# Ternary weight quantisation moved to the transposed layout, in twelve chunks, with the weights loaded in six pieces

## The chip, the cores and the metric

The program runs on the 8 NeuronCores of one Trainium2 chip. Every core gets its own batch entry (512 rows of 256) and a copy of all weights, and the cores exchange nothing. A core has TensorE (PE: matmuls), VectorE (DVE), ScalarE (ACT), GpSimd (POOL) and SyncE (SP, which here only issues DMAs); each works through its own list of instructions, and they wait for each other by semaphores. The metric is the device time of the slowest core in microseconds.

## What is computed

Per batch entry: layer norm, 32-head attention (head size 8) with a relative position bias, a residual, a layer norm and a gated feed-forward whose weights are quantised to three levels. Softmax needs each row's maximum.

```python
x = x + attn(_layernorm(x), wq, wk, wv, wo, rel_pos)   # softmax(q k^T / sqrt(8) + bias) v, then @ wo.T
x = x + ffn(_layernorm(x), w_gate_up, w_proj)
def ternary_quant(w_fp32, g=64):       # groups of 64 along a weight's row
    w = w_fp32.astype(bfloat16)
    w_g = w.reshape(-1, g)
    scale = clip(mean(abs(w_g), axis=-1, keepdims=True), 1e-08, None)
    q = clip(round(w_g / scale), -1, 1)
    w_hat = (q * scale).reshape(w.shape)
    return w + stop_gradient(w_hat - w)
gu = x @ ternary_quant(w_gate_up).T    # w_gate_up [2048, 256]
h = silu(gate) * up ; hn = rms_norm(h)
out = hn @ ternary_quant(w_proj).T     # w_proj [256, 1024]
```

## The kernel before

Heads go in 16 **units** u of two heads, two units to a group g. A unit needs two passes of score matmuls. The first gives the row maxima: eight **tiles** (u, i), each one matmul of 128 x 512 (`scores`, L858) into one of three score banks, from which VectorE adds the bias and takes the maxima (`maxima`, L754). The three banks go round in the order of `TURNS`, so TensorE may write turn n only when turn n - 3 has been read (`bank_free`). After the eighth tile GpSimd splits the maxima into three bf16 parts (`split_max`, four operations of 128 x 8, L731 to L734), TensorE transposes them (`max_T`, the turn "max"), ScalarE copies them out (`copy_max`, L780), and an SP DMA (L668) puts them into the rows of `q_op` that the second pass reads.

The second pass has four key blocks kt per unit: `shifted` (L878, two matmuls), `near` (L887, eight small matmuls of bias), the exponentials on ScalarE (L808), and per group and kt `values` (L908). `shifted` (u, kt) waits until the exponentials of (u, kt - 1) are done.

TensorE's and ScalarE's lists come from one table, `TENSOR_ORDER`: 64 steps of one shifted and one near, with tiles put between them by `AHEAD` (16 tiles ahead of the first step, so units 0 and 1 are read before it). GpSimd and VectorE go unit by unit.

The quantisation is spread over the attention in 8 chunks b of 128 x 768, in the weights' own layout, where a group of 64 lies along the free dimension of one partition. ScalarE makes absolute values and signs (`magnitudes`, L305 and L306) at places `MAGS_AT` of the table; for b >= 2 it waits there for `hat_ready` of chunk b - 2, as the buffers are two. VectorE sums groups, scales and compares (`scales`, L313 to L331) in eight pieces between the tiles of the units in `SCALES_AT`. GpSimd does five operations of 128 x 768 (`hat`, L710 to L723), at most three (`POOL_PIECES`) after each `split_max`. TensorE transposes the results in six turns "hat" (`weights_T`, L850: 48 transposes), and ScalarE copies them to `w_guT` and `w_pT` (`copy_hat`). The weights come in three DMAs of 1 MB: the first from ScalarE's queue at the start, the other two and `wo` from GpSimd's, after it waits for the operands of group 1 and ahead of `split_max(0)`.

Of the kernel before, what the change touches and what calls it, by code (L numbers as in the profile page):

```python
# [268 lines left out]
def g3(a):  # L269
    return a.rearrange("p (g e) -> p g e", e=QG)  # L270


def col(a):
    return a.unsqueeze(2).broadcast_to([P, a.shape[1], QG])


def raw_chunk(d, b):
    return d["w_raw"][:, CHUNK * b:CHUNK * b + CHUNK, :].rearrange("p n d -> p (n d)")


def raw_landed(eng, d, b):

    for part in range(3):
        if CHUNK * b + CHUNK > GU_TILES // 2 * part:
            eng.wait_ge(d["raw_in"][part], 16)


def quantisation(nc, d, sb, sem):

# [8 lines left out]
    hat_ready = d["hat_ready"] = sem("hat_ready")

    def magnitudes(act, b):  # L300
        raw_landed(act, d, b)
# [3 lines left out]
        nc.scalar.activation(w_abs[:, b % 2], raw_chunk(d, b), ACT.Abs).then_inc(signs_ready, 1)  # L305
        nc.scalar.activation(w_sgn[:, b % 2], raw_chunk(d, b), ACT.Sign).then_inc(signs_ready, 1)  # L306

    def scales(dve, chain, b, piece):

        if piece < CHUNK:  # L310
            groups = slice(NQ // CHUNK * piece, NQ // CHUNK * (piece + 1))
            dve.wait_ge(signs_ready, 2 * b + 1)
            d["scale_mark"] = chain.mark(nc.vector.tensor_reduce(w_sum[:, groups], g3(w_abs[:, b % 2])[:, groups],  # L313
                                                                 AX.X, ALU.add))
        elif piece == CHUNK:
            chain.landed(d["scale_mark"])
            if b >= 2:
                dve.wait_ge(hat_ready, b - 1)
            d["scale_mark"] = chain.mark(nc.vector.tensor_scalar(w_scale[:, b % 2], w_sum[:], 1.0 / QG, 1e-8,
                                                                 ALU.mult, ALU.max))  # L320
        elif piece == CHUNK + 1:
            chain.landed(d["scale_mark"])
            d["scale_mark"] = chain.mark(nc.vector.tensor_scalar(w_edge[:], w_scale[:, b % 2], 0.5 + 2.0 ** -9, None,
                                                                 ALU.mult))
        else:
            n = piece - CHUNK - 2
            groups = slice(NQ // CHUNK * n, NQ // CHUNK * (n + 1))
            chain.landed(d["scale_mark"])

            dve.wait_ge(signs_ready, 2 * b + 2)  # L330
            nc.vector.tensor_tensor(g3(w_big[:, b % 2])[:, groups], g3(w_abs[:, b % 2])[:, groups],  # L331
                                    col(w_edge[:, groups]), ALU.is_gt).then_inc(d["scale_ready"], 1)
# [4 lines left out]
def project_qkv(nc, d, sb, sem, x, wqk_t, wv_t, wo_t, rel_x, w_gu, w_p, eyes, fixed):
# [53 lines left out]
    def load_gate_up(eng, half):  # L391
        eng.dma_start(d["w_raw"][:, GU_TILES // 2 * half:GU_TILES // 2 * (half + 1), :],
                      w_gu[FF * half:FF * half + FF, :].rearrange("(t p) d -> p t d", p=P)
                      ).then_inc(d["raw_in"][half], 16)
# [924 lines left out]
```

## Time and profile before

| | |
|---|---|
| median of 3 runs | 229.88 us (229.46 to 230.15) |
| the profiled execution | 228.8 us, its slowest core spans 227.0 us |
| spans of the eight cores | 224.0 to 227.0 us |
| busy, of the span | PE 82%, DVE 68%, ACT 49%, POOL 41% |
| DVE L754 (tiles) | 128 x 703 ns, 86.9 us |

The span is from the first to the last instruction of the slowest core (core 2, which all rows below are of unless they say otherwise); the time outside it is 1.8 us. A busy share is a mean over stages with different limits, so what counts is who waits for whom in a stage.

### The profile page before, as it was taken

Reading aid. Unit: us, or ns where it says so; the run is one execution under the profiler, and the core shown is the slowest. Engines: PE = TensorE matmul, PEld = TensorE weight load, DVE = VectorE, ACT = ScalarE, POOL = GpSimd, SP = SyncE. Lnnn points to the kernel's source line nnn. Section 1 sums busy time; section 2 is a strip of 40 time slices with the busy share of each in tenths; the row PEclk is TensorE's granted clock in tenths of the full one; section 3 lists DMA queues with packets and bytes.
Section 4 is the critical chain, followed back from the end, with each engine's and each line's share of the span. In section 5 each row is a group of like instructions: output and inputs, shape, how many; then the busy total and the mean of one; then the engine's idle time right before and its main releaser. Section 6 shows DMA issues by size and latency. Waiting matters only on the chain.

```text
span 227.0 us, 3989 instructions; the slowest of 8 cores (224.0 to 227.0 us)
## 1 busy us (share of the span) xinstructions
PE 187.2 (82%) x1392; PEld 78.7 (35%) x1392; DVE 154.5 (68%) x440; ACT 112.0 (49%) x173; POOL 94.0 (41%) x147
## 2 busy tenths in 40 slices
PE   2589576459896879989995799999699967999993
PEld 0454411012121223323231133333112234888882
DVE  2857499729599998999899377777800379722321
ACT  3023350012645658868874375857458752353430
POOL 3505006190954979398919486100100002433341
PEclk9999955555599999999999699999679999999999
DMA  6972442942400130040130040100201000000101
GB/s 117 291 57 59 151 142 38 326 161 73 171 1 1 56 113 14 3 149 30 49 121 12 0 150 28 50 24 0 69 5 48 26 1 0 3 0 0 49 1 46
DMA packets 8929, 14.94 MB, mean 66 GB/s; under 512 B 1380, under 2 KB 5581, under 8 KB 8909
## 3 DMA queue, kind: packets, MB, share of 16 engines
q1 hardware_dynamic: 6445, 10.37, 15.7%
q0 software_dynamic: 624, 2.36, 3.5%
q10 hardware_dynamic: 1840, 1.96, 2.9%
q8 instruction: 11, 0.18, 0.3%
q14 instruction: 9, 0.07, 0.1%
HBM read 10.65 MB, written 3.93 MB: 64 GB/s over the span
## 4 chain that ended last, share of the span: by engine, by line
PE 48%; DVE 19%; POOL 9%; DMA 9%; ACT 6%; issue 5%; SPq 3%; ACTq 0%; POOLq 0%; DVEq 0%
DVE ps L754 9%; PE ps L878 9%; PE ps L908 9%; PE ps L858 8%; PE ps L1209 6%; PE ps L1222 5%; PE ps L887 4%; DMA q_op<-max_rows 4%; DMA eyes<-in_eyes 3%; ACT probs L808 2%; DMA k_op<-parts_scr 2%; PE ps L597 2%; SPq L253 2%; POOL w_dif L721 1%; POOL w_big L715 1%
## 5 line engine op out<-in xcount | busy, mean ns | idle before, releaser
L754 DVE CUSTOM_DVE_ANT_0 ps<-ps,toep 128x512 f32<-128x512 f32 x128 | 86.9, 703 | 20.3 <-PE ps L858 19.6
L808 ACT ACTIVATE probs<-ps 128x1024 f32<-128x1024 f32 x64 | 65.0, 1023 | 43.4 <-PE ps L887 43.1
L858 PE MATMUL ps<-k_op,q_op 72*128 72x512 bf16 x128 | 53.8, 439 | 4.5 <-DVE row_max L754 3.8
L878 PE MATMUL ps<-q_op,k_op 123*128 123x512 bf16 x128 | 42.1, 413 | 7.2 <-DMA q_op<-max_rows 5.8
L908 PE MATMUL ps<-probs,v_st 128*16 128x512 f32 x256 | 36.5, 636 | 0.4 <-ACT probs L808 0.4
L858 PEld LDWEIGHTS ps<-k_op,q_op 72*128 72x128 bf16 x128 | 12.6, 101 | 49.2 <-DVE row_max L754 33.4
L887 PE MATMUL ps<-near_t,hot 96*32 96x160 bf16 (+2 forms) x512 | 21.7, 243 | 0.0
L715 POOL TENSOR_TENSOR w_big<-w_big,w_sgn 128x768 bf16<-128x768 bf16 x8 | 13.1, 1642 | 14.9 <-DVE w_big L331 14.9
L754 DVE DVE_READ_ACCUMULATOR2_ANT row_max<- 128x1 f32 x128 | 18.0, 141 | 0.0
L1039 DVE RECIPROCAL sums_T<-sums_T 96x128 f32<-96x128 f32 (+1 forms) x5 | 7.1, 1424 | 15.8 <-DMA sums_T<-ctx_scr 15.8
L878 PEld LDWEIGHTS ps<-q_op,k_op 123*128 123x128 bf16 x128 | 10.3, 100 | 21.2 <-issue 9.6
L887 PEld LDWEIGHTS ps<-near_t,hot 96*32 96x32 bf16 x512 | 8.0, 96 | 27.7 <-issue 27.6
L1081 DVE TENSOR_TENSOR probs<-probs,ps 128x256 f32<-128x256 f32 x16 | 6.7, 420 | 15.3 <-PE ps L1209 13.7
L1209 PE MATMUL ps<-xnT,w_guT 128*128 128x256 f16 x128 | 16.4, 273 | 0.7 <-ACT xnT L1132 0.7
L731 POOL CAST max_parts<-row_max 128x8 bf16<-128x8 f32 x16 | 3.3, 204 | 32.8 <-DVE row_max L754 23.9
L1222 PE MATMUL ps<-w_pT,probs 128*128 128x256 f32 x64 | 16.7, 383 | 0.0
L1008 POOL TENSOR_TENSOR rstd<-var_eps,consts 128x1 f32<-128x1 f32 x4 | 2.4, 605 | 31.5 <-DVE var_eps L1060 31.5
L331 DVE TENSOR_TENSOR w_big<-w_abs,w_edge 128x256 bf16<-128x256 bf16 x24 | 14.5, 603 | 0.0
L1027 POOL TENSOR_TENSOR probs<-probs 128x256 f32<-128x256 f32 x12 | 8.7, 725 | 13.1 <-ACT probs L1150 13.1
L1139 ACT ACTIVATE probs<-ps 128x256 f32<-128x256 f32 x16 | 6.2, 384 | 15.5 <-PE ps L1209 15.5
L1209 PEld LDWEIGHTS ps<-xnT,w_guT 128*128 128x128 bf16 x128 | 12.4, 98 | 3.8 <-ACT xnT L1132 0.8
L721 POOL TENSOR_TENSOR w_dif<-w_big,w_bf 128x768 bf16<-128x768 bf16 x8 | 13.2, 1644 | 0.6
(112 smaller groups left out, 228.8 us busy)
## 6 DMA issues: line engine op xcount, KB each, us to landing
q_op<-parts_scr SPq DMA_DIRECT2D x24, 96.0 KB
k_op<-parts_scr SPq DMA_DIRECT2D x21, 96.0 KB
ctx_scr<-ctx_sb SPq DMA_DIRECT2D x7, 256.0 KB, 2.0
parts_scr<-split SPq DMA_DIRECT2D x3, 384.0 KB, 4.5
w_raw<-in_w_gu ACTq DMA_DIRECT2D x1, 1024.0 KB, 10.3
w_raw<-in_w_gu POOLq DMA_DIRECT2D x1, 1024.0 KB, 8.8
w_raw<-in_w_p POOLq DMA_DIRECT2D x1, 1024.0 KB, 11.0
wqk<-in_wqk_t SPq DMA_DIRECT2D x1, 512.0 KB, 7.0
```

Of the source, the lines that this page charges most:

```text
L331: nc.vector.tensor_tensor(g3(w_big[:, b % 2])[:, groups], g3(w_abs[:, b % 2])[:, groups], col(w_edge[:, groups]), ALU.is_gt).then_inc(d["s ...
L715: chain.link(nc.gpsimd.tensor_tensor(w_big[:, b % 2], w_big[:, b % 2], w_sgn[:, b % 2], ALU.mult))
L721: chain.link(nc.gpsimd.tensor_tensor(w_dif[:], w_big[:, b % 2], w_bf[:, b % 2], ALU.subtract))
L754: nc.vector.tensor_tensor_reduce(out=ps[:, bank, :], in0=ps[:, bank, :], in1=toep[:, P * qt:P * qt + S][:, ::-1], scale=1.0, scalar=-3.0e3 ...
L808: nc.scalar.activation(probs[:, kt % 2, 2 * pair:2 * pair + 2, :], ps[:, bank:bank + 2, :], ACT.Exp).then_inc(exp_done, 1)
L858: nc.tensor.matmul(ps[:, bank_of("tile", u, i), :], q_op[0:QK_ROWS, head, P * qt:P * qt + P], k_op[0:QK_ROWS, head, :], start=True, stop=T ...
L878: last = nc.tensor.matmul(ps[:, SHIFT_BANK + 2 * pair + s, :], k_op[0:ALL_ROWS, head, P * kt:P * kt + P], q_op[0:ALL_ROWS, head, :], start ...
L887: last = nc.tensor.matmul(ps[32 * j:32 * j + 32, SHIFT_BANK + 2 * (u % 2) + s, lo:hi], hot[:], near_t[:, off:off + hi - lo], start=False, ...
L908: last = nc.tensor.matmul(ps[32 * h:32 * h + VW, CTX_BANK, :], v_st[:, kt, GH * g + h, :], probs[:, kt % 2, h, :], start=(kt == 0), stop=( ...
L1027: nc.gpsimd.tensor_tensor(sq_sum, sq_sum, squares[n % 2], ALU.add).then_inc(sq_added, 1)
L1209: last = nc.tensor.matmul(ps[:, banks[n % 2], 0:HALF_S], w_guT[:, i % C, first:first + P], x_T[:, i, cols], start=(i == 0), stop=(i == 2 * ...
L1222: last = nc.tensor.matmul(ps[:, DOWN[half][v], 0:D], hidden_T[n % 3][:, P * v:P * v + P], w_pT[:, j, :], start=(j == 0), stop=(j == NF - 1 ...
```

## The change

The host hands over both weights transposed, and they are quantised where they will be used, so nothing is transposed on the chip. A group of 64 now lies across 64 partitions. Twelve chunks b of 128 x 512 replace eight of 128 x 768. Per chunk: ScalarE's absolute values and signs (`magnitudes`, after: L295, L296), at tile (2 + b, 3) of the table; one matmul with a matrix of ones in two 64 x 64 blocks (`group_sums`, the new turn "sum" ahead of tile (3 + b, 2)), which puts a group's sum on all its partitions; on VectorE a scale from the bank (`scales`) and a comparison (`over_half`, two SBUF inputs), ahead of and behind that tile's maxima; on GpSimd four operations of 128 x 512 (`difference`, `signed`) after `split_max(3 + b)`, the last of which writes `w_guT` or `w_pT`. The six weight DMAs of 0.5 MB are issued by GpSimd after `split_max` of units 1 to 6, and `wo` after that of unit 7; the 1 MB DMA of ScalarE's queue is gone, and so is GpSimd's wait for group 1's operands. ScalarE still waits at `magnitudes(b)` for `hat_ready` of chunk b - 2. Three memsets build the ones. TensorE waits for all twelve chunks ahead of the feed-forward.

```diff
-SCALES_AT = {1: 0, 2: 1, 4: 2, 5: 3, 7: 4, 8: 5, 10: 6, 11: 7}
-MAGS_AT = {(0, 4): 0, (1, 1): 1, (3, 2): 2, (4, 4): 3, (6, 2): 4, (7, 4): 5, (9, 2): 6, (10, 4): 7}
-HAT_AT = {(6, 2): 0, (8, 2): 1, (9, 4): 2, (12, 2): 3, (14, 0): 4, (15, 2): 5}
-POOL_PIECES = 3
+MAGS_AT = {(2 + b, 3): b for b in range(STEPS)}
+SUM_AT = {(3 + b, 2): b for b in range(STEPS)}
+RAW_AFTER = {1 + n: n for n in range(RAWS)}
...
     def magnitudes(act, b):
-        raw_landed(act, d, b)
+        act.wait_ge(d["raw_in"][b // RAW_STEPS], 16)
 
         if b >= 2:
             act.wait_ge(hat_ready, b - 1)
...
+    def group_sums(pe, b, bank):
+        pe.wait_ge(signs_ready, 2 * b + 1)
+        nc.tensor.matmul(ps[:, bank, :], d["grp_ones"][:], w_abs[:, b % 2], start=True, stop=True
+                         ).then_inc(sums_done, 1)
+
+    def scales(dve, b, bank):
+        dve.wait_ge(sums_done, b + 1)
+        if b >= 2:
+            dve.wait_ge(hat_ready, b - 1)
+        nc.vector.tensor_scalar(w_scale[:, b % 2], ps[:, bank, :], 1.0 / QG, 1e-8, ALU.mult, ALU.max
+                                ).then_inc(scale_ready, 1)
+
+    def over_half(dve, b):
+        dve.wait_ge(scale_ready, b + 1)
+        nc.vector.scalar_tensor_tensor(out=w_over[:, b % 2], in0=w_scale[:, b % 2], scalar=0.5 + 2.0 ** -9,
+                                       in1=w_abs[:, b % 2], op0=ALU.mult, op1=ALU.is_lt).then_inc(over_ready, 1)
+
+    def difference(chain, b):
+        chain.eng.wait_ge(scale_ready, b + 1)
+        chain.link(nc.gpsimd.tensor_tensor(w_dif[:], w_scale[:, b % 2], w_abs[:, b % 2], ALU.subtract))
+        chain.link(nc.gpsimd.tensor_tensor(w_dif[:], w_abs[:, b % 2], w_dif[:], ALU.add))
+
+    def signed(chain, b):
+        chain.eng.wait_ge(over_ready, b + 1)
+        chain.eng.wait_ge(signs_ready, 2 * b + 2)
+        chain.link(nc.gpsimd.tensor_tensor(w_dif[:], w_dif[:], w_over[:, b % 2], ALU.mult))
+        nc.gpsimd.tensor_tensor(result(b), w_dif[:], w_sgn[:, b % 2], ALU.mult).then_inc(hat_ready, 1)
...
-        pool.wait_ge(d["ops_in"][1], 16 * LOADS)
-        load_gate_up(pool, 1)
-        pool.dma_start(d["w_raw"][:, GU_TILES:W_TILES, :].rearrange("p (c t) d -> p c (t d)", c=C),
-                       w_p.rearrange("(c p) f -> p c f", p=P)).then_inc(d["raw_in"][2], 16)
-        pool.dma_start(d["wo"][:], wo_t.rearrange("(c p) n -> p c n", p=P)).then_inc(d["wo_in"], 16)
...
-        act.wait_ge(ext_ready, 1)
-        load_gate_up(act, 0)
...
-            for _ in range(POOL_PIECES if u else 0):
-                if done < 4 * STEPS:
-                    hat(*divmod(done, 4))
-                    done += 1
+            if u in RAW_AFTER:
+                d["load_raw"](pool, RAW_AFTER[u])
+            if u == max(RAW_AFTER) + 1:
+                d["load_wo"](pool)
+            for b in range(STEPS):
+                if sum_u[b] == u:
+                    quantise["difference"](chain, b)
+                if sum_u[b] == u:
+                    quantise["signed"](chain, b)
```

On GpSimd, before, between `split_max(5)` and `split_max(6)` (L731 to L734 are `split_max`):

```order
L731 CAST max_parts<-row_max 128x8 [waits maxT_done,s_maxed]
L732 TENSOR_TENSOR max_rest<-row_max,max_parts 128x8 [waits pool_own]
L733 CAST max_parts<-max_rest 128x8 [waits pool_own]
L734 TENSOR_TENSOR max_parts<-max_rest,max_parts 128x8 [waits pool_own]
L715 TENSOR_TENSOR w_big<-w_big,w_sgn 128x768 [waits scale_ready]
L717 TENSOR_TENSOR w_big<-w_big,w_scale 128x768 [waits pool_own]
L710 CAST w_bf<-w_raw 128x768 [waits raw_in1,hat_ready,raw_in0,pool_own]
L721 TENSOR_TENSOR w_dif<-w_big,w_bf 128x768 [waits pool_own]
```

And now, between `split_max(5)` (L697 to L700) and `split_max(6)`:

```order
L697 CAST max_parts<-row_max 128x8 [waits maxT_done,s_maxed]
L698 TENSOR_TENSOR max_rest<-row_max,max_parts 128x8 [waits pool_own]
L699 CAST max_parts<-max_rest 128x8 [waits pool_own]
L700 TENSOR_TENSOR max_parts<-max_rest,max_parts 128x8 [waits pool_own]
L393 DMA w_raw<-in_w_p 128x4x256
L317 TENSOR_TENSOR w_dif<-w_scale,w_abs 128x512 [waits scale_ready]
L318 TENSOR_TENSOR w_dif<-w_abs,w_dif 128x512 [waits pool_own]
L323 TENSOR_TENSOR w_dif<-w_dif,w_over 128x512 [waits signs_ready,over_ready,pool_own]
L324 TENSOR_TENSOR w_guT<-w_dif,w_sgn 128x512 [waits pool_own]
```

A whole chunk, from difference to `hat_ready`, now stands behind one `split_max` with a DMA issue ahead of it; before, its pieces lay across two or three units.

On ScalarE, now, where `magnitudes(4)` stands, in the row of tile (6, 3) (L768 are exponentials, L752 is `copy_max`):

```order
L768 ACTIVATE probs<-ps 128x1024 [waits st_done]
L295 ACTIVATE w_abs<-w_raw 128x512 [waits hat_ready,raw_in2]
L296 ACTIVATE w_sgn<-w_raw 128x512
L768 ACTIVATE probs<-ps 128x1024 [waits pv_done,st_done]
L752 CAST max_rows<-ps 24x128 [waits max_in1,maxT_done]
```

The exponentials of (2, 2) stand behind the wait for `hat_ready` of chunk 2, which GpSimd makes after `split_max(5)`; ten places of the list have this form. On TensorE, now, in the step behind (L808 is a tile, L828 is `shifted`, L858 `values`):

```order
L858 MATMUL ps<-probs,v_st 16x512 [waits exp_done]
L858 MATMUL ps<-probs,v_st 16x512 x3
L808 MATMUL ps<-k_op,q_op 128x512 [waits s_maxed]
L828 MATMUL ps<-q_op,k_op 128x512 [waits exp_done]
L828 MATMUL ps<-q_op,k_op 128x512
L808 MATMUL ps<-k_op,q_op 128x512 [waits s_maxed]
```

This is values (1, 1), tile (6, 6), shifted (2, 3), tile (6, 7), and unit 7 has the same pattern: the unit's eighth tile stands behind the `shifted` that waits for the exponentials behind `magnitudes`. In units 4, 5 and from 8 on the eighth tile stands ahead of it. The parts and places of the tiles and `shifted` in the list are otherwise as before.

## Rows read from the trace of the kernel before

**Rows 1.** The page: span; a DMA's size and us to landing.
```profile
span 227.0 us, 3989 instructions; the slowest of 8 cores (224.0 to 227.0 us)
...
ctx_scr<-ctx_sb SPq DMA_DIRECT2D x7, 256.0 KB, 2.0
```

**Rows 2.** The chain that ended last, 29 to 49 us: start, us, what.
```profile
29.67 4.94 DMA k_op<-parts_scr
...
35.23 1.11 POOL w_raw L392
...
37.05 0.72 POOL wo L472
...
39.76 8.05 DMA q_op<-max_rows
...
47.94 1.01 PE ps L878 x2
```

**Rows 3.** Timeline of VectorE: maxima of tiles (0,0), (0,7), (3,7), (15,7); start, us.
```profile
31.64 0.64 DVE L754 CUSTOM_DVE_ANT_0 ps<-ps,toep 128x512 f32<-128x512 f32 x1
...
36.09 0.73 DVE L754 CUSTOM_DVE_ANT_0 ps<-ps,toep 128x512 f32<-128x512 f32 x1
...
64.26 0.74 DVE L754 CUSTOM_DVE_ANT_0 ps<-ps,toep 128x512 f32<-128x512 f32 x1
...
159.21 0.70 DVE L754 CUSTOM_DVE_ANT_0 ps<-ps,toep 128x512 f32<-128x512 f32 x1 [0.68 <-PE ps L858]
```

**Rows 4.** Groups: line, engine, tile, count, busy us, mean ns, idle before.
```profile
L723 POOL TENSOR_TENSOR w_all<-w_bf,w_dif 128x768 bf16<-128x768 bf16 x8 | 13.2, 1652 | 0.4
...
L305 ACT ACTIVATE w_abs<-w_raw 128x768 bf16<-128x768 f32 x8 | 6.7, 842 | 5.1 <-POOL w_all L723 5.1
...
L542 DVE SCALAR_TENSOR_TENSOR rest<-ps,gains,split 128x512 f32<-128x512 f32 x4 | 3.0, 750 | 6.4 <-ACT split L571 6.4
```

**Rows 5.** Timeline of GpSimd: split_max of unit 1, then pieces of a chunk.
```profile
44.10 0.27 POOL L731 CAST max_parts<-row_max 128x8 bf16<-128x8 f32 x1 [5.08 <-DVE row_max L754]
...
45.14 1.63 POOL L715 TENSOR_TENSOR w_big<-w_big,w_sgn 128x768 bf16<-128x768 bf16 x1
```

**Rows 6.** Timeline of ScalarE behind a wait for GpSimd's last piece.
```profile
70.49 0.84 ACT L305 ACTIVATE w_abs<-w_raw 128x768 bf16<-128x768 f32 x1 [3.73 <-POOL w_all L723]
71.24 0.83 ACT L306 ACTIVATE w_sgn<-w_raw 128x768 bf16<-128x768 f32 x1
...
72.12 1.91 ACT L808 ACTIVATE probs<-ps 128x1024 f32<-128x1024 f32 x2
```

**Rows 7.** Timeline of VectorE and GpSimd running side by side, 78 to 83 us.
```profile
78.41 1.63 POOL L721 TENSOR_TENSOR w_dif<-w_big,w_bf 128x768 bf16<-128x768 bf16 x1
...
78.88 1.45 DVE L331 TENSOR_TENSOR w_big<-w_abs,w_edge 128x256 bf16<-128x256 bf16 x1
...
80.12 1.70 POOL L723 TENSOR_TENSOR w_all<-w_bf,w_dif 128x768 bf16<-128x768 bf16 x1
...
82.64 0.41 DVE L331 TENSOR_TENSOR w_big<-w_abs,w_edge 128x256 bf16<-128x256 bf16 x1
```

**Rows 8.** Windows: us; busy (count) of PE, PEld, DVE, ACT, POOL; clock, DMA share, GB/s.
```profile
38.00:48.00 10.00, 2.93 (x7) 0.73 (x8) 5.98 (x21) 0.26 (x1) 4.38 (x10) 0.50 0.88 264
122.00:126.00 4.00, 0.31 (x1) 0.01 (x1) 3.04 (x9) 1.02 (x1) 3.57 (x8) 1.00 0.00 0
126.00:131.00 5.00, 4.95 (x33) 1.37 (x34) 2.24 (x7) 1.87 (x4) 1.64 (x2) 0.66 0.07 27
```

**Rows 9.** Timeline of GpSimd: first operation of split_max in units 14 and 15.
```profile
152.72 0.19 POOL L731 CAST max_parts<-row_max 128x8 bf16<-128x8 f32 x1 [6.33 <-DVE row_max L754]
...
160.03 0.19 POOL L731 CAST max_parts<-row_max 128x8 bf16<-128x8 f32 x1 [6.31 <-DVE row_max L754]
```

**Rows 10.** Timeline of ScalarE: first exponentials on core 0 and on core 2.
```profile
45.83 1.02 ACT L808 ACTIVATE probs<-ps 128x1024 f32<-128x1024 f32 x1 [7.78 <-PE ps L887]
...
50.24 1.02 ACT L808 ACTIVATE probs<-ps 128x1024 f32<-128x1024 f32 x1 [10.51 <-PE ps L887]
```

More of the change, by code:

```diff
@@ L211, in build @@
         d["parts_out"] = [sem(f"parts_out{g}") for g in range(NG)]
-        d["raw_in"] = [sem("raw_in0"), sem("raw_in1"), sem("raw_in2")]
-        d["magnitudes"], d["scales"] = quantisation(nc, d, sb, sem)
+        d["raw_in"] = [sem(f"raw_in{n}") for n in range(RAWS)]
+        quantise = quantisation(nc, d, sb, sem)
         projections = project_qkv(nc, d, sb, sem, x, wqk_t, wv_t, wo_t, rel_x, w_gu, w_p, eyes, fixed)
-        d["sync_later"] = projections["sync_later"]
-        layers = attention(nc, d, sb, sem, out)
+        for name in ("sync_later", "load_raw", "load_wo"):
+            d[name] = projections[name]
+        layers = attention(nc, d, sb, sem, out, quantise)
         with nc.Block() as block:
@@ L266, in load_keys @@
                       ).then_inc(d["ops_in"][g % SLOTS], 16)
[L269 to L285, printed above, removed]
 def quantisation(nc, d, sb, sem):
+    ps, w_raw = d["ps"], d["w_raw"]
@@ L303, in magnitudes @@
         if b >= 2:
             act.wait_ge(hat_ready, b - 1)
[L305 to L332, printed above, removed]
@@ L389, in project_qkv, with load_raw @@
     STATIC = slice(BASE, P)
[L391 to L394, printed above, removed]
+    def load_raw(eng, n):
+        steps = d["w_raw"][:, RAW_STEPS * n:RAW_STEPS * n + RAW_STEPS, :]
+        if n < GU_STEPS // RAW_STEPS:
+            src = w_gu[:, WB * n:WB * n + WB].rearrange("(c p) f -> p c f", p=P)
+        else:
+            rows = RAW_STEPS * WB // D * P
+            first = rows * (n - GU_STEPS // RAW_STEPS)
+            steps = steps.rearrange("p b (j o) -> p (b j) o", o=D)
+            src = w_p[first:first + rows, :].rearrange("(j p) o -> p j o", p=P)
+        eng.dma_start(steps, src).then_inc(d["raw_in"][n], 16)
     def parts_to_dram(sp, g, count):
@@ L843, in bank_free @@
             else:
[L844 to L852 removed]
+                pe.wait_ge(d["scale_ready"], n + 1)
         def scores(u, i):
@@ L913, in tensor @@
         pe.wait_ge(d["ids_ready"], 1)
-        steps = {"tile": scores, "max": lambda u, _: max_T(u), "hat": lambda n, _: weights_T(n),
+        steps = {"tile": scores, "max": lambda u, _: max_T(u), "sum": lambda n, _: quantise["group_sums"](pe, n, bank_of("sum", n, 0)),
                  "shifted": shifted, "near": near, "values": values, "project_v": project_v}
         for kind, n, i in TENSOR_ORDER:
-            if kind in ("tile", "max", "hat"):
+            if kind in ("tile", "max", "sum"):
                 bank_free(TURN_OF[kind, n, i])
```

122 lines of the change are left out of this document (46 added, 76 removed).

## The prediction

> **What bounds the kernel now.** I read the chain of waits first, then the groups, then the timelines engine by engine. Two things bound the stretch from 28 to 183 us. The first is the start of the attention. The chain goes through the operands of group 1, which GpSimd waits for until 34.6, then through its three DMA issues (35.23 to 37.77), `split_max(0)`, and an SP DMA of 6 KB that takes 8.05 us to land; the first `shifted` starts at 47.94 [rows 2]. In that stretch the DMA engines are 0.88 busy at 264 GB/s, TensorE works 2.93 of 10 us and its granted clock is 0.50, the lower level, 1.2 GHz [rows 8]: the 6 KB queue behind the 2.25 MB that GpSimd had just asked for. The second is a ring of engines: TensorE's tiles wait for VectorE's banks, the turns "max" for GpSimd, `shifted` for ScalarE's exponentials. From the maxima of tile (3,7), over at 65.0, to those of (15,7), over at 159.9, the twelve units take 94.9 us [rows 3], 7.9 each; the last ones, with no quantisation left, take 7.31 [rows 9] and are TensorE's own.
>
> **The start.** Maxima of tile (0,7) start at 36.09 [rows 3] and are over at 36.8. From 37.8, where GpSimd is free now, to the DMA's start at 39.76 are 2.0 us [rows 2]; so that DMA now starts at about 38.8. What it takes without the 2.25 MB is bounded by 2.0 us (256 KB in quiet stretches [rows 1]) and 8.05 (if the queue isn't the reason); I take 2, so 40.8. TensorE must also issue sixteen tiles first. VectorE reads a tile every 0.64 us (31.64 to 36.09 for seven [rows 3]) and has no sums between them any more, so (1,7) is written at about 41.2. `shifted` (0,0): **41.2 instead of 47.94, -6.7 us**.
>
> The first raw DMA now leaves at about 44.4, behind `split_max(1)` (36.8, eight tiles and a pause of 0.6 for the turn "max", 1.1 of splitting, 0.7 of issue). `magnitudes(0)` stands ahead of the second exponentials, which would start near 47.3. Landing takes 2 to 8 us (a 1 MB load without much else is not in these rows); with 4, ScalarE is 2 us late there, and as TensorE's steps are slow at the lower clock, most of that is absorbed: +0.2, at most +4. The stretch from the first `shifted` to (3,7) stays 17.1 us [rows 2, 3] by this, since the lower clock sets it.
>
> **Costs of the parts.** VectorE: eight tiles x 0.64; `scales` and `over_half` cost at most 0.75 each by the nearest row, a 128 x 512 with one PSUM and one SBUF input [rows 4], 0.62 beside the 0.14 of overlap. `over_half` reads two SBUF tensors while GpSimd works. A comparison of that kind took 1.45 and not 0.41 us while GpSimd's `w_dif` ran, until that was over, and GpSimd's next operation took 1.70, not 1.65 [rows 4, 7]. So I add 0.6 (half a GpSimd operation; bounds 0 and 1.2) on VectorE and 0.3 (0 to 0.7) on GpSimd. A unit on VectorE: 5.1 + 1.2 + 0.6 = 7.0 us, under TensorE's 7.3. TensorE: 48 transposes out, twelve matmuls in, both about 3 us in all: nothing.
>
> The Trainium skill (SBUF, "Who interferes with whom") says that a VectorE instruction with two SBUF inputs and a GpSimd one that reads SBUF exclude each other for the whole instruction. Rows 7 agree for VectorE; by the rule GpSimd would lose the full 0.7 us per chunk, and the sum below would be some 2 us higher.
>
> GpSimd: 128 x 768 takes 1.65 [rows 4], a third less is 1.10, and with a fixed part like that of the small ones 1.15; pitch 1.22 (0.07 between two). Four: 3 x 1.22 + 1.15 = 4.8, plus 0.3. `split_max` is 1.04 from its first to the next operation, 0.06 behind the maxima [rows 5]. A DMA issue is 0.72 [rows 2] + 0.05, in units 3 to 7.
>
> **The wait that this makes.** Chunk b - 2 is finished by GpSimd behind `split_max(b + 1)`, and ScalarE stands at `magnitudes(b)`, ahead of exponentials, until it is. So from the last maxima of a unit to the end of those exponentials: 0.1 + 1.0 + 4.8 + 0.3 = 6.2 on GpSimd, then two ScalarE operations at two thirds of 0.75 pitch [rows 6], 1.1 with the semaphore, then 1.07 of exponentials [rows 10]: **8.4 us, and 9.2 where a DMA issue stands in it.** That wait exists before the change too (5.1 us in all, two times [rows 4], one of 3.73 [rows 6]), where the pieces of a chunk were already half done. What is late next: the `shifted` behind the exponentials, then every tile behind it, VectorE, and the next `split_max`.
>
> Count from the maxima of (3,7), in us. Unit 4 is VectorE's: 7.0. Unit 5: `copy_max(3)` stands behind `magnitudes(2)` and frees the bank of tile (5,0): 7.0 + 1.1 + 0.3 = 8.4, read from 8.8, then 7.0: 15.8. Units 6 and 7: the eighth tile stands behind the waiting `shifted`, so the loop is closed: 9.2 + 0.43 of the first matmuls + 0.42 + 0.7 of tile and maxima = 10.75 each: 26.5, 37.3. Unit 8: VectorE's again, 44.3. From here the eighth tile is ahead of the waiting `shifted`. From that `shifted` to the next eighth maxima a unit takes 8.2 (the rest of a unit of 7.3, tile and maxima), and the `shifted` may start at the eighth maxima of the unit before its own + 8.4 (9.2 once more). Unit 9: 37.3 + 9.2 + 8.2 = 54.7. Two units on share one 8.4 and one 8.2, with TensorE's own pace in between: 10 to 14 end at 62.0, 71.3, 78.6, 87.9, 95.2. Unit 15: 7.3, so **102.5 us against 94.9: +7.5**.
>
> **The sum.** -6.7 + 0.2 + 7.5 = +1.0 on core 2. This core was the last to begin: first exponentials at 45.83 on the earliest core, 50.24 on core 2 [rows 10], and the gain at the start is smaller where the DMA took less. The slowest core afterwards begins with less advantage: +0.5. Against the profiled execution's 228.8 (span 227.0 and 1.8 around it) that is 230.3; the median of the runs shown, 229.88, lies 1.1 above that execution, so **231.3 us**. Nothing changes behind 160 us: the last chunk is done a unit before the attention ends.
>
> **The rivals.**
> - **The gain at the start stays, the wait doesn't close (faster).** If the way from the maxima to the exponentials is under 5.7 us, units 6 and 7 are TensorE's own (7.3 - 1.55), and under about 6.5 no `shifted` waits. Then twelve units take 88 us and the time is 229.9 - 6.7 + 0.5 - 7 = 217. With 7.5 us of it (GpSimd's operations nearer 1.0, no mutual waits), half of the waiting goes: about 226. For it: the two waits before cost little [rows 4]. Against: GpSimd's rows leave 6.2 us for its part alone. Chance 0.30, nearly all of it for the milder form.
> - **TensorE's clock (slower).** In 122 to 126 us TensorE hardly worked and in 126 to 131 the granted clock was 0.66 with TensorE busy for 4.95 of 5 us [rows 8]; at the upper level that work is some 3.3 us, so such a fall costs about 1.7. TensorE pauses before `shifted` of units 6, 7 and 8 for up to 3 us here. Two to four falls: 235 to 238. It decides where a pause is as long as the one in those rows. Chance 0.17.
> - **The start doesn't gain (the change doesn't do this part).** If the 6 KB take 8 us for another reason, or the first raw load lands late and holds ScalarE, at most 2 us are won: 236. Against it stands the DMA share of 0.88 [rows 8]. Chance 0.10.
> - **The forecast,** 229.5 to 233.5: chance 0.43.
>
> **How the numbers follow.** The likeliest case gives 231.3. The range takes in the milder faster case, the clock and the lost start: 225.5 to 237. A measurement of this kernel tells about 0.3%, 0.7 us. Faster: 0.30 and 0.05 of the forecast's lower edge, 0.35. Same (229.2 to 230.6): 0.14 of the forecast. Slower: the rest, 0.51.
>
> **What would show it.** Right: the 6 KB DMA of unit 0 lands in 2 to 3 us and the first `shifted` starts near 41; ScalarE's waits at its absolute values go to GpSimd's last operation, ten of them, some 2 to 4 us each; units 6 and 7 take over 10 us from one `split_max` to the next, the later ones a little over 8. Wrong: four GpSimd operations in under 4 us; absolute values that wait for nothing; a first `shifted` still at 45 or later; or granted clocks of 0.5 between 60 and 160 us in more places than before. The forecast is most sensitive to the way from the maxima to the exponentials, as 1 us on it is about 2 on each closed pair of units.

## The result, and the profile after

| | before | after |
|---|---|---|
| median of 4 runs each, same chip | 230.01 us (229.46 to 230.62) | **238.84 us** (237.19 to 240.22) |
| ratio, with its 95% interval | | **1.036** (1.027 to 1.046) |
| profiled execution, span of its slowest core | 228.8, 227.0 (core 2) | 237.19, 235.3 (core 4) |

The forecast was 231.3 with a range up to 237.0: the change is slower, as thought, but by 8.8 us and not by 1.4. In some executions the cores of one die run at a lower clock and the time is some per cent longer: the ratios leave these executions out, and so do the medians given for the experiments, of which three are left with one execution.

The page of the changed kernel, core 4 (the second and third parts are tenths of busy time in 40 slices of 5.9 us, then the chain):

```profile
PE 193.4 (82%) x1345; PEld 77.8 (33%) x1356; DVE 153.2 (65%) x400; ACT 106.5 (45%) x171; POOL 97.5 (41%) x162
...
PEclk9999775556995695999799999999859999999998
...
PE 43%; POOL 17%; DVE 16%; ACT 8%; DMA 8%; issue 6%; ACTq 1%; POOLq 0%; DVEq 0%
```

GpSimd holds 17% of the chain that ended last. Between 65 and 118 us the granted clock falls three times (slices 13 and 14, 16, 20). Three places tell where the time is, the counterparts of [rows 2, 3]: SP's first transfer of maxima and the first `shifted`, then the eighth maxima of units 3 and 15.

```profile
37.67 0.81 SPq L654 DMA_DIRECT2D q_op<-max_rows  x1
```

```profile
39.80 1.06 PE L828 MATMUL ps<-q_op,k_op 123*128 123x512 bf16 x2
```

```profile
58.13 0.73 DVE L727 CUSTOM_DVE_ANT_0 ps<-ps,toep 128x512 f32<-128x512 f32 x1
...
167.67 0.70 DVE L727 CUSTOM_DVE_ANT_0 ps<-ps,toep 128x512 f32<-128x512 f32 x1 [0.68 <-PE ps L808]
```

The 6 KB land 2.1 us after their issue instead of 8.05. Unit 3 is read at 58.9 instead of 65.0, so the start gained 6.1 us. Unit 15 is read at 168.4 instead of 159.9: the twelve units between take **109.5 us instead of 94.9**. Behind that both kernels need 67 us to the end of the span. The loss is all in the twelve units. This compares the slowest cores, 2 before and 4 after; by the median of the eight cores the start gained 3.8 us (62.8 to 58.9) and the twelve units lost 13.1 (95.7 to 108.7).

The groups of the quantisation (line, engine, tile, count, busy us, mean ns, idle before it):

```profile
L323 POOL TENSOR_TENSOR w_dif<-w_dif,w_over 128x512 bf16<-128x512 bf16 x12 | 14.8, 1234 | 0.9
...
L317 POOL TENSOR_TENSOR w_dif<-w_scale,w_abs 128x512 bf16<-128x512 bf16 x12 | 13.9, 1160 | 0.1
L312 DVE SCALAR_TENSOR_TENSOR w_over<-w_scale,w_abs 128x512 bf16<-128x512 bf16 x12 | 13.8, 1152 | 0.0
...
L324 POOL TENSOR_TENSOR w_guT<-w_dif,w_sgn 128x512 bf16<-128x512 bf16 x8 | 10.5, 1317 | 0.6
L295 ACT ACTIVATE w_abs<-w_raw 128x512 bf16<-128x512 f32 x12 | 7.5, 629 | 38.6 <-POOL w_guT L324 27.6 <-POOL w_pT L324 5.7 <-DMA w_raw<-in_w_gu 5.3
```

ScalarE stands at its absolute values for 38.6 us, 33.3 of them for GpSimd, where it was 5.1 before [rows 4]. The chain of waits shows what one such wait starts (start, us, what), from the end of GpSimd's four operations on chunk 0 to those on chunk 2:

```profile
64.72 1.16 POOL w_guT L324
65.96 0.07 ACT w_abs L295
...
66.50 0.61 ACT w_sgn L296
67.11 0.15 ACT max_rows L752
67.28 3.41 DMA q_op<-max_rows
70.74 1.04 PE ps L828 x2
...
72.59 1.71 PE ps L858 x8
...
77.41 0.70 DVE ps L727
...
78.23 0.20 POOL max_parts L697
...
79.99 1.17 POOL w_dif L317
```

From 70.3 to 80.4 us the granted clock is 0.50. This ring passes through every engine once per unit: GpSimd's last operation, ScalarE's two and its copy of the maxima, SP's transfer, `shifted`, eight matmuls of `values` that take 1.71 us at the lower clock, the eighth tile, `split_max`. The windows of units 5, 6, 7, 8 and 9 (us; busy and count of PE, PEld, DVE, ACT, POOL; granted clock, DMA share, GB/s) show both kinds of loss side by side:

```profile
65.60:78.10 12.50, 9.67 (x54) 2.38 (x51) 7.44 (x20) 7.83 (x12) 6.63 (x10) 0.69 0.22 72
78.10:89.60 11.50, 9.07 (x66) 2.31 (x66) 7.38 (x20) 4.45 (x7) 6.46 (x9) 0.80 0.35 103
89.60:100.50 10.90, 9.25 (x68) 2.65 (x68) 7.11 (x20) 5.49 (x9) 6.46 (x9) 0.79 0.16 50
100.50:108.00 7.50, 5.83 (x53) 1.63 (x52) 6.62 (x18) 2.21 (x3) 6.44 (x9) 1.00 0.48 154
108.00:119.30 11.30, 9.57 (x76) 2.72 (x77) 7.33 (x18) 8.51 (x13) 5.35 (x8) 0.85 0.03 11
```

### The profile page after: what moved, and what is told of

It reads as the page before. It is cut to its first block, busy times and chain, and to the rows that moved or that the text cites. A ratio compares the mean times of both kernels' runs of the same rounds, so it can differ in the third digit from the quotient of the medians.

```text
span 235.3 us, 3864 instructions; the slowest of 8 cores (231.0 to 235.3 us)
## 1 busy us (share of the span) xinstructions
PE 193.4 (82%) x1345; PEld 77.8 (33%) x1356; DVE 153.2 (65%) x400; ACT 106.5 (45%) x171; POOL 97.5 (41%) x162
## 3 DMA queue, kind: packets, MB, share of 16 engines
q0 software_dynamic: 944, 3.41, 4.7%
## 4 chain that ended last, share of the span: by engine, by line
PE 43%; POOL 17%; DVE 16%; ACT 8%; DMA 8%; issue 6%; ACTq 1%; POOLq 0%; DVEq 0%
PE ps L828 10%; DVE ps L727 8%; PE ps L858 7%; PE ps L808 6%; PE ps L1159 6%; PE ps L1172 5%; ACT probs L768 4%; DMA q_op<-max_rows 4%; PE ps L837 4%; POOL w_dif L318 3%; POOL w_dif L323 3%; POOL w_dif L317 3%; POOL w_guT L324 3%; DMA eyes<-in_eyes 3%; PE ps L595 2%
## 5 line engine op out<-in xcount | busy, mean ns | idle before, releaser
L727 DVE CUSTOM_DVE_ANT_0 ps<-ps,toep 128x512 f32<-128x512 f32 x128 | 85.9, 712 | 31.1 <-PE ps L808 30.6
L768 ACT ACTIVATE probs<-ps 128x1024 f32<-128x1024 f32 x64 | 64.6, 1017 | 28.3 <-PE ps L837 27.9
L808 PE MATMUL ps<-k_op,q_op 72*128 72x512 bf16 x128 | 55.2, 449 | 3.8 <-DVE row_max L727 2.0
L828 PE MATMUL ps<-q_op,k_op 123*128 123x512 bf16 x128 | 44.4, 433 | 11.2 <-ACT probs L768 8.6
L858 PE MATMUL ps<-probs,v_st 128*16 128x512 f32 x256 | 39.2, 679 | 0.4 <-ACT probs L768 0.4
L697 POOL CAST max_parts<-row_max 128x8 bf16<-128x8 f32 x16 | 3.0, 189 | 68.2 <-DVE row_max L727 68.2
L808 PEld LDWEIGHTS ps<-k_op,q_op 72*128 72x128 bf16 x128 | 12.7, 103 | 52.0 <-DVE row_max L727 29.2
L295 ACT ACTIVATE w_abs<-w_raw 128x512 bf16<-128x512 f32 x12 | 7.5, 629 | 38.6 <-POOL w_guT L324 27.6
L837 PE MATMUL ps<-near_t,hot 96*32 96x160 bf16 (+2 forms) x512 | 22.3, 250 | 0.9 <-issue 0.7
L828 PEld LDWEIGHTS ps<-q_op,k_op 123*128 123x128 bf16 x128 | 10.0, 102 | 27.7 <-ACT probs L768 15.4
L323 POOL TENSOR_TENSOR w_dif<-w_dif,w_over 128x512 bf16<-128x512 bf16 x12 | 14.8, 1234 | 0.9
L318 POOL TENSOR_TENSOR w_dif<-w_abs,w_dif 128x512 bf16<-128x512 bf16 x12 | 14.5, 1209 | 0.9
L977 POOL TENSOR_TENSOR probs<-probs 128x256 f32<-128x256 f32 x12 | 8.7, 724 | 13.1 <-ACT probs L1100 13.1
L317 POOL TENSOR_TENSOR w_dif<-w_scale,w_abs 128x512 bf16<-128x512 bf16 x12 | 13.9, 1160 | 0.1
L312 DVE SCALAR_TENSOR_TENSOR w_over<-w_scale,w_abs 128x512 bf16<-128x512 bf16 x12 | 13.8, 1152 | 0.0
```

The source lines that it names most:

```text
L312: nc.vector.scalar_tensor_tensor(out=w_over[:, b % 2], in0=w_scale[:, b % 2], scalar=0.5 + 2.0 ** -9, in1=w_abs[:, b % 2], op0=ALU.mult, o ...
L317: chain.link(nc.gpsimd.tensor_tensor(w_dif[:], w_scale[:, b % 2], w_abs[:, b % 2], ALU.subtract))
L318: chain.link(nc.gpsimd.tensor_tensor(w_dif[:], w_abs[:, b % 2], w_dif[:], ALU.add))
L323: chain.link(nc.gpsimd.tensor_tensor(w_dif[:], w_dif[:], w_over[:, b % 2], ALU.mult))
L727: nc.vector.tensor_tensor_reduce(out=ps[:, bank, :], in0=ps[:, bank, :], in1=toep[:, P * qt:P * qt + S][:, ::-1], scale=1.0, scalar=-3.0e3 ...
L768: nc.scalar.activation(probs[:, kt % 2, 2 * pair:2 * pair + 2, :], ps[:, bank:bank + 2, :], ACT.Exp).then_inc(exp_done, 1)
```

## The experiments

Two theories stood after the result. **The wait**: nearly all of the loss is ScalarE's wait for GpSimd and what it starts. **The operations**: the new work itself, above all `over_half` and GpSimd's operations beside each other, costs it. "Twelve units" below is the stretch from the maxima of (3,7) to those of (15,7) in the profiled execution: on its slowest core, then the median and the range of all eight, as where the clock falls differs from core to core.

| kernel | us | ratio to before (95%) | twelve units: slowest core; median (range) | `over_half`, mean |
|---|---|---|---|---|
| before | 228.5 to 230.0 | 1 | 94.9; 95.7 (94.9 to 96.6) | |
| the change | 237.71 | 1.036 (1.027 to 1.046) | 109.5; 108.7 (106.2 to 109.8) | 1.15 |
| three buffers | 222.93 (one) | | 95.8; 95.8 (92.6 to 97.0) | 1.29 |
| magnitudes late | 223.30 | 0.979 (0.967 to 0.991) | 97.0; 94.6 (93.8 to 97.0) | 1.25 |
| both | 222.96 | 0.973 (0.963 to 0.984) | 96.5; 96.1 (93.3 to 96.6) | 1.28 |
| PSUM operand, magnitudes early | 233.55 (one) | | 107.0; 103.6 (101.1 to 107.0) | 0.68 |
| late, `over_half` moved, SBUF | 219.94 (one) | | 94.6; 91.2 (90.1 to 94.6) | 1.04 |
| late, `over_half` moved, PSUM | **214.96** | **0.937** (0.927 to 0.947) | 87.4; 85.5 (85.5 to 87.6) | 0.68 |
| the same, all late, three buffers | 214.61 | 0.939 (0.928 to 0.950) | 87.4; 85.3 (85.3 to 87.5) | 0.68 |

**Take the wait away by a third buffer.**

```diff
-    w_abs = sb("w_abs", [P, 2, WB], BF16)        # w_sgn too; all uses b % 3
+    w_abs = sb("w_abs", [P, 3, WB], BF16)
-        if b >= 2:
-            act.wait_ge(hat_ready, b - 1)
+        if b >= 3:
+            act.wait_ge(hat_ready, b - 2)
```

> The changed kernel with three buffers instead of two for absolute values and signs, so that ScalarE waits at chunk b for chunk b - 3 and not b - 2. Ring theory (a chunk's GpSimd work behind split_max holds ScalarE, and so the exponentials): the waits at the absolute values go to zero, units 4 to 14 fall from 7.5 to 12.5 us each to 7.3 to 7.7, and the time from 238.8 to about 220. Port theory (VectorE's comparisons, 1.15 us each beside GpSimd, make the stage VectorE's): units stay near 8.5 and the time stays above 232. Queue theory (loads issued in the attention delay the small DMAs of the maxima): unit 5 keeps its 12 us, the others fall, 224 to 228.

Measured: 222.93 us, some 14 us under the profiled execution of the change. ScalarE waits for GpSimd nowhere any more; its only idle time at `w_abs` is 4.7 us for the first raw load. The twelve units take 95.8 us with the same operations, `over_half` even longer (1.29 us), and on every core less than on any core of the change. The wait and its train are the loss. From unit 9 to unit 14 a unit takes 8.0 us and not the 7.3 to 7.7 expected. The clock is 1.00 in unit 5, but in the next two it is not, with no wait for GpSimd ahead of them (core 7, the same windows):

```profile
65.00:73.00 8.00, 7.01 (x66) 2.23 (x65) 7.27 (x19) 5.23 (x8) 6.61 (x10) 1.00 0.31 107
73.00:82.20 9.20, 7.41 (x65) 2.03 (x58) 7.73 (x20) 4.57 (x7) 6.47 (x9) 0.88 0.44 133
82.20:91.90 9.70, 9.42 (x69) 2.64 (x68) 6.96 (x21) 5.91 (x9) 6.46 (x9) 0.76 0.20 63
```

**Move one wait.** `MAGS_AT` puts chunk 2 at (4, 6) instead of (4, 3), behind `copy_max(3)`; the other eleven stay.

> The changed kernel with the absolute values of chunk 2 alone placed at tile (4,6) instead of (4,3), so that copy_max(3) and its DMA no longer stand behind the wait for chunk 0. If the miss in unit 5 (12.5 us against 8.8 forecast) is copy_max(3) and its 3.4 us DMA behind that wait, unit 5 falls to 8.5 to 9.5 us and the time by 3 to 4 us, to about 235.5. If unit 5 is held by the exponentials behind the same wait or by traffic, it stays above 11 us and the time within 1 us of 238.8.

Measured: 235.16 and 235.43 us, ratio 1.029 (1.014 to 1.044). That is the 235.5 expected, but the intervals don't tell it from the change's 1.036. Unit 5 takes 8.0 to 8.1 us on cores 0 to 3, 6 and 7 of the profiled execution, but units 6, 7 and 8 take 11.0, 11.5 and 10.0 (on core 4 of the change 11.5, 10.8 and 7.5, and unit 9 11.3): the twelve units are 105.6 to 108.7 us. What unit 5 cost too much is gone, and most of the loss stays: with the waits behind it, the ring closes one unit later.

The change's own eight cores hold the same comparison. On cores 1, 2 and 3 unit 5 takes 8.0 us and the twelve units 106.2 to 108.2; on 0, 4, 5 and 7 it takes 12.1 to 12.8 and they take 109.3 to 109.8. ScalarE's wait ahead of it is as long (5.28 and 5.22 us on cores 2 and 4). One thing that differs is which of two transfers is issued first, on core 2 the maxima's by 0.2 us, on core 4 the raw load by 0.5:

```profile
66.13 0.74 SPq L654 DMA_DIRECT2D q_op<-max_rows  x1
66.32 0.75 POOL L393 DMA_DIRECT2D w_raw<-in_w_gu  x1
```

```profile
66.76 0.74 POOL L393 DMA_DIRECT2D w_raw<-in_w_gu  x1
67.02 0.24 ACT L752 CAST max_rows<-ps 24x128 bf16<-24x128 f32 x1
...
70.74 1.04 PE L828 MATMUL ps<-q_op,k_op 123*128 123x512 bf16 x2 [1.04 <-DMA q_op<-max_rows]
```

The other thing is the clock: in unit 5 the granted clock is 0.95 on core 2 and 0.69 on core 4. Core 6 parts the two. Its maxima are issued only 0.1 us ahead of the raw load, their transfer takes 4.1 us, and `shifted` (3,0) waits for it as on core 4, but the clock stays up (0.95), and unit 5 takes 9.7 us:

```profile
68.52 0.75 SPq L654 DMA_DIRECT2D q_op<-max_rows  x1
68.64 0.75 POOL L393 DMA_DIRECT2D w_raw<-in_w_gu  x1
...
72.69 0.61 PE L828 MATMUL ps<-q_op,k_op 123*128 123x512 bf16 x2 [1.57 <-DMA q_op<-max_rows]
```

```profile
67.60:77.30 9.70, 7.67 (x58) 1.85 (x50) 6.77 (x19) 6.27 (x11) 6.50 (x9) 0.95 0.18 58
```

So of the 4.1 to 4.8 us between the cores, the late transfer makes 1.7, and 2.4 to 3.1 come with the fall of the clock. A later kernel (the PSUM operand with early magnitudes) has the same three kinds of cores: unit 5 takes 7.5 us without the late transfer (4 and 7), 9.8 with it at a clock of 1.00 (6), and 11.3 to 12.7 with both (the others). Why the clock fell on some cores and not on core 6 stays open.

**Move all waits.**

```diff
-MAGS_AT = {(2 + b, 3): b for b in range(STEPS)}
+MAGS_AT = {(2 + b, 7 if b >= 2 else 3): b for b in range(STEPS)}
```

> The changed kernel with the absolute values of chunks 2 to 11 at tile (2 + b, 7) instead of (2 + b, 3), buffers as they were. Ring theory: GpSimd has four tiles more (some 3 us), the waits of 2.2 to 5.2 us shrink to under 2, and the time falls by 8 to 14 us, to 225 to 231. Port theory: nothing changes for VectorE, 237 to 239.

Measured: 223.30 us, ratio 0.979 (0.967 to 0.991), faster than before, and below the 225 to 231 expected. ScalarE's work, buffers and order of chunks are those of the change; it only asks four tiles later, when GpSimd is done. Its waits for GpSimd sum to 2.0 us, in place of 33.3. From unit 9 to unit 14 a unit takes 8.0 us. The two cures together give 222.96:

> Three buffers and late magnitudes together. Theory (all of the loss in the change is ScalarE's wait for GpSimd, and the late place already hides it but for 2.0 us in three waits): no waits at the magnitudes, 223-224.5, within 1 us of the late-magnitudes kernel. Rival (the remaining 0.2-1.4 us waits still start a fall of TensorE's clock in units 6 and 7): units 6 and 7 fall from 9.7 to 8.0 and the time to 220-221.

No wait for GpSimd is left, and nothing more is won that the intervals could tell.

**The start alone, in the kernel before.** GpSimd's wait for the operands of group 1 is removed and its three DMAs are issued after `split_max` of units 1, 2 and 3.

> The kernel before, with GpSimd's wait for the operands of group 1 taken out and its three DMAs issued after split_max of units 1, 2 and 3: the start's part of the change alone. If the 6 KB of maxima waited behind the 2.25 MB, the first shifted matmul moves from 43 to 48 us down to 40 or 41 and the time falls by 4 to 6.5 us, to 223.5 to 226. If the DMA is slow for another reason, the first shifted moves by 1 us and the time stays above 228.5.

Measured: 227.43 us against 228.71 of the kernel before on the same chip, ratio 0.997 (0.991 to 1.003): no change, though the first `shifted` starts 3 to 7 us earlier (at 41.35 instead of 46.64 on core 6). The gain is given back. On core 6 `shifted` (1,0) waits for its maxima, whose 6 KB are issued at 45.34, behind a raw load of 1 MB issued at 44.55, and take 6.2 us:

```profile
51.59 1.04 PE L884 MATMUL ps<-q_op,k_op 123*128 123x512 bf16 x2 [1.34 <-DMA q_op<-max_rows]
```

From 60 to 64 us TensorE there works all of the time at a clock of 0.50; the kernel before has 0.90 in the same stretch:

```profile
60.00:64.00 4.00, 4.00 (x27) 1.08 (x29) 3.18 (x12) 1.26 (x2) 1.52 (x6) 0.50 0.01 2
```

```profile
60.00:64.00 4.00, 3.74 (x23) 0.95 (x19) 2.91 (x9) 1.88 (x3) 1.50 (x2) 0.90 0.01 2
```

The maxima of (3,7) are over 1.7 us earlier than before on this core, and those of (15,7) start at 157.88 and 157.95. How much of the 5.3 us is owed to the transfer and how much to the clock isn't settled.

**The loads.** Two variants move the issues of the raw loads; the second is the late-magnitudes kernel with everything one unit later.

> The changed kernel with its six loads of raw weights issued two each behind split_max of units 1, 2 and 3, and wo behind that of unit 4. Theory as predicted (each issue lengthens GpSimd's way by 0.8 us in units 3 to 7, and so the wait): units 6 and 7 fall from 11.5 and 10.8 by 0.8 each, unit 5 stays long (12.5) since its wait came with the early place; total about 236-238, 0 to 2 us below the changed kernel. Rival 1 (the loads disturb the small transfers of maxima, 5.2 and 3.4 us where 2.1 were seen alone): the two loads at unit 1 make the one of unit 1 land later still, 1 to 4 us slower, 240. Rival 2: units 6 and 7 are long for another reason (they are 9.7 without any wait), no change.

> The late-magnitudes kernel with the whole quantisation one unit later: loads behind split_max of units 2 to 7, sums in units 4 to 15. Theory (the 6 KB transfer of maxima of unit 1 waits behind the load of raw weights issued 1 us ahead of it): shifted(1,0) waits 0 to 0.3 us for it instead of 1.1 to 1.9, and TensorE's clock rises 1 to 2 us earlier, total 221.5-223.5. Rival (the transfer is held by the slot's operands or the load of unit 2 hits the next transfer as hard): the stall moves by one unit and the time stays at 224, or grows by up to 2 us because the last chunk is finished later.

Measured: 237.34 and 239.71 us for the first, no change. With the issues out of units 6 and 7, these take 10.2 and 10.0 instead of 11.5 and 10.8 on its slowest core, but unit 8 takes 10.4 instead of 7.5, and the sum of the twelve is 108.6. Unit 5 tells more: here the 256 KB of `wo` are issued beside the transfer of maxima, 0.5 us ahead of it on seven cores, where unit 5 takes 10.2 to 12.6 us, and 0.6 us behind it on core 5, where it takes 8.0. On two of the seven, 1 and 4, `shifted` (3,0) doesn't wait for the transfer, and the 10.3 and 10.2 us go with a granted clock of 0.69 and 0.70. The second gives 226.11, ratio 0.987 (0.982 to 0.992), no better than its base. Its rival fits: the maxima of unit 1 no longer wait, but the first load is now issued only one unit ahead of its use, and ScalarE stands 6.87 us for it at `magnitudes(0)`, at 57.22.

**The wait for the first load.** The change with chunk 0 alone at (2, 7):

> The changed kernel with magnitudes of chunk 0 alone at tile (2, 7) instead of (2, 3). Theory (in the prediction, the first load holds ScalarE for 0.2 us of path): the 5.3 us wait for the load falls to 0-3 us and the first units end up to 1 us earlier, but the later units are paced by the wait for GpSimd; total 238-239.5, no change. Rival (this wait delays the exponentials and with them the rise of TensorE's clock): 2 to 4 us less, 235-237.

Measured: 235.95 and 237.57 us, ratio 1.034 (1.021 to 1.046), which the intervals don't tell from the change's 1.036. Of that wait 1.5 us is gone on the slowest core (3.74 instead of 5.26), and the twelve units take 108.5 us by the median of the cores, against 108.7: as the theory said, though the times alone would allow the rival's 2 us.

**The operations.** With the waits gone, a unit still takes 8.0 us where TensorE works 7.3. `over_half` is the suspect, so it was given one SBUF input instead of two. It compares here with the unrounded, unclamped sum in the bank:

```diff
-        nc.vector.scalar_tensor_tensor(out=w_over[:, b % 2], in0=w_scale[:, b % 2], scalar=0.5 + 2.0 ** -9,
+        nc.vector.scalar_tensor_tensor(out=w_over[:, b % 2], in0=ps[:, bank, :], scalar=(0.5 + 2.0 ** -9) / QG,
...                                    # directly behind scales; the bank is free when over_half is done
-                pe.wait_ge(d["scale_ready"], n + 1)
+                pe.wait_ge(d["over_ready"], n + 1)
```

> The late-magnitudes kernel, with over_half reading the summed bank in PSUM (unclamped and unrounded sum times (0.5+2^-9)/64) instead of w_scale, directly behind scales; one SBUF operand instead of two. Theory (an operation of VectorE with two SBUF operands and one of GpSimd hold each other up): over_half falls from 1.25 us to 0.75 (the nearest row with a PSUM operand, L542, is 0.75), GpSimd's products from 1.37 to 1.15-1.20, units 8 to 14 from 8.0 to about 7.5, and the run from 224.1 to 219-221. Rival 1 (the operation itself costs that much beside any work): over_half stays above 1.1 us and the time within 1 us of 224. Rival 2 (TensorE, busy 7.3 us of each 8.0, sets the unit): over_half falls but units stay at 7.8-8.0, 223-224.

> Control for the PSUM operand: the same kernel (late magnitudes, over_half directly behind scales, bank held until over_half is done), but over_half reads w_scale from SBUF again. Theory (it is the second SBUF operand): over_half 1.2-1.5 us, GpSimd's product beside it 1.48, units near 8.0, 223-226. Rival (the gain came from the new place of over_half, or from the comparison without its own wait): 215-217.

Measured: **214.96 us** with the PSUM operand, ratio 0.937; the control, which has the same order and the same wait for the bank but reads `w_scale`, gives 219.94. The control misses its own expectation of 223 to 226: the new place of `over_half` is worth some 3 us by itself. By the median of the cores the twelve units go from 94.6 (late) over 91.2 (new place) to 85.5 (PSUM operand), on the slowest core from 97.0 over 94.6 to 87.4. In the quiet units 10 to 14 most comes from the place: 8.0, 7.4 and 7.2 us each. The timeline of VectorE and GpSimd, first in the late kernel, then in the one with the PSUM operand:

```profile
120.88 1.15 POOL L318 TENSOR_TENSOR w_dif<-w_abs,w_dif 128x512 bf16<-128x512 bf16 x1
121.10 0.14 DVE L727 DVE_READ_ACCUMULATOR2_ANT row_max<- 128x1 f32 x1
121.10 1.48 DVE L312 SCALAR_TENSOR_TENSOR w_over<-w_scale,w_abs 128x512 bf16<-128x512 bf16 x1
122.11 1.48 POOL L323 TENSOR_TENSOR w_dif<-w_dif,w_over 128x512 bf16<-128x512 bf16 x1
```

```profile
114.30 0.68 DVE L311 SCALAR_TENSOR_TENSOR w_over<-ps,w_abs 128x512 bf16<-128x512 f32 x1
114.69 1.15 POOL L317 TENSOR_TENSOR w_dif<-w_abs,w_dif 128x512 bf16<-128x512 bf16 x1
...
115.92 1.15 POOL L322 TENSOR_TENSOR w_dif<-w_dif,w_over 128x512 bf16<-128x512 bf16 x1
```

And in the control, between them, `over_half` in its new place:

```profile
118.04 0.74 DVE L312 SCALAR_TENSOR_TENSOR w_over<-w_scale,w_abs 128x512 bf16<-128x512 bf16 x1
118.31 1.48 POOL L318 TENSOR_TENSOR w_dif<-w_abs,w_dif 128x512 bf16<-128x512 bf16 x1
```

In the late kernel, with two SBUF inputs, `over_half` starts under GpSimd's operation and ends 0.55 us behind the end of that (122.58 against 122.03), and GpSimd's next one takes 1.48 instead of 1.15. In the control it comes ahead of GpSimd's operation: it takes 0.74, and only GpSimd pays, with 1.48. With one SBUF input neither is longer than alone: all twelve take 0.68, and GpSimd's 1.15. The Trainium skill (SBUF, "Who interferes with whom") says that such an instruction of VectorE and a GpSimd instruction that reads SBUF hold each other up, whichever comes second, and by that the PSUM operand is the cure. The rows agree. They show GpSimd losing 0.33 us, where 0.47 us of `over_half` lie over its operation (122.11 to 122.58). In the kernel without this mutual wait, the lock, TensorE works 7.14 us of every 7.20:

```profile
105.20:112.40 7.20, 7.14 (x73) 2.22 (x66) 6.58 (x19) 5.65 (x9) 5.36 (x8) 1.00 0.39 125
112.40:119.60 7.20, 7.14 (x73) 2.18 (x66) 6.58 (x19) 5.29 (x9) 5.35 (x8) 1.00 0.05 17
```

**Both in the other order, and all together.**

> The changed kernel with over_half on the PSUM bank as in the run before (directly behind scales), and magnitudes at the change's own early places. Theory (two separate costs: the lock between over_half and GpSimd's products, worth 9 us once no wait is left, and ScalarE's wait): the chunk costs VectorE 1.37 instead of 1.84 and GpSimd's way 5.5 instead of 6.2, so the waits stay but shrink from 2.2-5.2 us to 1.5-4.5; units 10 to 14 alternate at about 7.2 and 8.5, unit 5 stays at 11-12; 228-232 in all. Rival (the waits exist only since the lock lengthens both ways): waits fall below 1 us and the time is 215-218 as with the late places.

> The PSUM operand, all twelve magnitudes at tile (2+b, 7), and three buffers. Theory: the remaining waits on GpSimd (0.8, 1.0, 0.3) and most of the first one for raw weights (5.5) are gone, exponentials behind it start earlier: 212-214.5 against 215.0. Rival: neither wait is on the path, 214.5-215.5.

Measured: the PSUM operand with the change's own early places gives 233.55 us, and the waits at `w_abs` for GpSimd still sum to 29.3 us. By the median of the cores the twelve units go from 108.7 to 103.6: place and operand of `over_half` together are worth 5.1 us of them with the ring closed, and 9.1 with it open (94.6 to 85.5). On the slowest cores it is 2.5 and 9.6, but there the clock decides: on core 4, where 7.2 and 8.5 was expected of units 10 to 14, each of the long ones takes 10.4 to 10.5 and holds a fall of the granted clock, while on five cores without one they alternate at 7.6 to 7.8 and 8.5 to 8.6, against 8.0 and 9.2 in the change. Core 4 in a part of unit 10, then core 7 in units 9 and 10:

```profile
117.10:120.30 3.20, 3.20 (x19) 0.56 (x17) 2.60 (x8) 1.82 (x2) 3.04 (x3) 0.50 0.39 141
```

```profile
102.90:111.50 8.60, 7.79 (x68) 2.38 (x69) 6.58 (x20) 6.12 (x10) 5.34 (x8) 1.00 0.02 5
111.50:119.20 7.70, 6.93 (x65) 1.96 (x63) 6.62 (x20) 4.63 (x7) 5.35 (x8) 1.00 0.35 111
```

All together, with no wait for GpSimd and 1.0 us for the first load, is 214.61, which can't be told from 214.96: its rival holds, the last small waits were off the path.

## Why the prediction was wrong, step by step

- **The start: right on the slowest core.** Forecast for core 2 were 2 us for the 6 KB, a first `shifted` 6.7 us earlier and (3,7) read at 58.5 (65.0 - 6.7 + 0.2). On the slowest core after, they are 2.1 us, 39.80 (forecast 41.2), and 58.9. Two errors cancel in the last: `shifted` came 1.4 us earlier still, and the stretch to (3,7) took 19.1 us instead of 17.1.
- **The wait: right in kind.** Of the ten waits forecast for GpSimd nine came on core 4, of 2.25 to 5.2 us (33.3 in all), and ten on cores 1, 2 and 3. GpSimd's way is as forecast: four means sum to 4.9 us, against 4 x 1.15 + 0.3.
- **The lock: right per chunk.** `over_half` lost 0.47 us (1.15 against 0.68; forecast 0.6) and GpSimd 0.27 (forecast 0.3). But it was priced as a term of its own; its worth depends on the ring: with its new place 5.1 us of the twelve units where that is closed and 9.1 where it is open, by the median of the cores.
- **Unit 5: the step that failed.** It was to be read from 8.8 us after (3,7), "then 7.0". Tile (5,0) was read 8.9 us after it, as forecast. The rest took 10.3 us: `copy_max(3)`, held by ScalarE's wait, sends its transfer at 67.28, which lands 3.41 us later behind a raw load issued at 66.76, and `shifted` (3,0) with all tiles behind it starts at 70.74; and from 70.3 to 80.4 TensorE's clock is at its lower level (0.50). The unit takes 12.5 instead of 8.8. By core 6 (9.7, a late transfer too, without the fall) some 0.9 us of this miss is the transfer and 2.8 the fall of the clock, which the likeliest case left out. On the cores where the transfer was issued 0.2 us or more ahead of the load it took 8.0, and units 5 to 9 took 48.5 us (core 2), against 53.6 on core 4 and 47.7 in the forecast. I followed the copy only to the bank that it frees, not to the transfer that it feeds and the pause behind it.
- **The clock, set apart as a rival.** It gave two to four falls at pauses, each 1.7 us, and 235 to 238; three came, and 237.19 was the profiled time. In units 5 to 9 TensorE works 43.4 us, where five quiet units of the same tiles (7.26 each, three buffers, unit 9) would be 36.3: 7 us more in three falls, 2.4 each where 1.7 was forecast, if the work is the same. From unit 4 to unit 15 the change has two or three falls on every core, the three-buffer kernel none to two, so the likeliest case, which has the waits, should have had falls too. That the rival's 235 to 238 holds the profiled time is in part luck, as it added the falls to units priced too short. How much of the time the falls cost by themselves wasn't measured, beyond the comparison with core 6: no run kept the waits and changed the clock.
- **The other units**: 6.7 for 7.0, 11.5 and 10.8 for 10.75 each, 7.5 for 7.0, 11.3 for 10.4, 42.2 for 40.5 (10 to 14), 6.9 for 7.3. Together with unit 5 109.5 for 102.5: +14.6 us where +7.5 was forecast. That is the whole miss of the profiled time (237.2 for 230.3).
- **TensorE's pace of 7.3** for a unit without waits was too low for this code: it is 8.0 with the lock, where neither TensorE (7.3) nor VectorE (7.4) works all of the time, 7.4 with `over_half` moved, and 7.2 without the lock.
